# Graph layers on one core: 127 columns for the edge products, sums of squares in PSUM, three of sixteen hidden tiles on ScalarE

**Profile.** How to read it: one execution, slowest core, us unless ns; L and a number is a source line. 1 busy time by engine, 2 the same in 40 slices (tenths; PEclk the granted TensorE clock), 3 DMA queues, 4 the chain that set the end, 5 groups by cost and what they waited for, 6 DMA issues and landing times.

```text
span 3025.4 us, 98521 instructions
## 1 busy us (share of the span) xinstructions
PE 2629.1 (87%) x19792; PEld 2452.4 (81%) x20130; DVE 2573.6 (85%) x10517; ACT 2786.7 (92%) x18627; POOL 2734.8 (90%) x7515
## 2 busy tenths in 40 slices
PE   5888699888888888889888888888898888888897
PEld 4766488888888888888888888888888888888887
DVE  4877399888888888889888888888898888888898
ACT  3888599999999999999999999999999999999998
POOL 2556599999999999999999999999999999999998
PEclk9999799999999999999999999999999999999999
DMA  3343200000000000000000000000000000000000
GB/s 96 112 125 95 62 6 8 8 8 7 8 9 9 8 9 6 8 9 8 9 8 6 9 8 8 9 6 8 9 8 9 8 6 9 8 8 8 6 8 7
DMA packets 117454, 58.04 MB, mean 19 GB/s; under 512 B 32064, under 2 KB 115520, under 8 KB 117056
## 3 DMA queue, kind: packets, MB, share of 16 engines
q1 hardware_dynamic: 117056, 54.69, 6.6%
HBM read 35.78 MB, written 18.87 MB: 18 GB/s over the span
## 4 chain that ended last, share of the span: by engine, by line
ACT 50%; POOL 29%; issue 10%; PE 7%; DVE 2%; DMA 1%; SPq 0%; POOLq 0%; ACTq 0%; DVEq 0%
ACT junk L717 38%; POOL hid L842 28%; ACT hida L708 6%; PE psum L559 4%; ACT sd L725 2%; ACT y L588 2%; PE psum L400 1%; ACT att L625 1%; DVE acc L1099 1%; PE psum L552 1%; DMA c_kept<-c 0%; PE psum L487 0%; POOL fin L848 0%; PE psum L520 0%; PE psum L433 0%
## 5 line engine op out<-in xcount | busy, mean ns | idle before, releaser
L842 POOL TENSOR_SCALAR hid<-ab 128x128 f32<-128x128 f32 x7168 | 2500.2, 368 | 79.8 <-PE psum L559 77.8
L717 ACT ACTIVATE junk<-psum 128x128 f32<-128x128 f32 x8192 | 2396.8, 615 | 68.5 <-PE psum L559 62.2
L717 ACT ACTIVATION_READ_ACCUMULATOR junk<-psum 128x1 f32 x8192 | 2328.8, 548 | 0.0
L1099 DVE SCALAR_TENSOR_TENSOR acc<-psum,wt,acc 128x128 f32<-128x128 f32 x8064 | 2159.1, 335 | 0.0
L559 PE MATMUL psum<-w2c,hid 128*128 128x128 f32 x14336 | 1960.9, 278 | 215.4 <-DVE acc L1099 162.8
L559 PEld LDWEIGHTS psum<-w2c,hid 128*128 128x128 f32 x14336 | 1963.4, 195 | 66.4
L552 PE MATMUL psum<-cb,ones 128*128 128x512 bf16 x1727 | 667.5, 386 | 82.1 <-DVE acc L1099 59.9
L708 ACT ACTIVATE hida<-ab 128x128 f32<-128x128 f32 x1024 | 525.8, 737 | 0.0
L552 PEld LDWEIGHTS psum<-cb,ones 128*128 128x128 bf16 x2048 | 200.8, 98 | 353.9 <-DVE acc L1099 334.2
L1071 DVE RECIPROCAL rs<-sd 128x16 f32<-128x16 f32 x512 | 129.7, 253 | 320.1 <-ACT sd L725 317.0
L725 ACT ACTIVATE sd<-ss,eps_c 128x16 f32<-128x16 f32 x512 | 311.5, 608 | 43.0 <-issue 43.0
(11 more groups left out here) (124 smaller groups left out, 1217.5 us busy)
## 6 DMA issues: line engine op xcount, KB each, us to landing
cb<-c_kept SPq DMA_DIRECT2D x512, 10.5 KB
c_kept<-c SPq DMA_DIRECT2D x48, 128.0 KB, 3.1
xq<-in_x_dram SPq DMA_DIRECT2D x16, 256.0 KB, 2.8
adjq<-in_adj_dram SPq DMA_DIRECT2D x16, 256.0 KB, 2.9
x_all<-in_x_dram SPq DMA_DIRECT2D x16, 256.0 KB, 3.4
adj_all<-in_adj_dram SPq DMA_DIRECT2D x16, 256.0 KB, 3.8
adjr<-in_adj_dram SPq DMA_DIRECT2D x16, 256.0 KB, 2.8
a_kept<-ats SPq DMA_DIRECT2D x16, 256.0 KB, 2.4
```

The costliest lines, as they stand in the source:

```text
L717: last = nc.scalar.activation(junk[:, slot * J + m, :], z_of(c, m), ACT.Square, accum_out=ss[:, slot, m:m + 1])
L842: last = nc.gpsimd.tensor_scalar(hid[:, h % HR, m, :], ab[:, buf, 0, :], BIG, ab[:, buf, 1, j:j + 1], ALU.min, ALU.max)
L1099: nc.vector.scalar_tensor_tensor(out=a, in0=z_of(c, m), scalar=wt[:, slot, m:m + 1], in1=before, op0=ALU.mult, op1=ALU.add).then_inc(s_acc, 1)
```

**Starting point.**

- median of 3 runs: 3032.64 us (3024.51 to 3070.53)
- the profiled execution, time: 3027.22 us
- its span: 3025.4 us
- busy: ScalarE (ACT): 2786.7 us, 92%
- busy: GpSimd (POOL): 2734.8 us, 90%
- busy: TensorE matmul (PE): 2629.1 us, 87%
- busy: VectorE (DVE): 2573.6 us, 85%
- granted TensorE clock, mean: 0.975

**Task.**

```python
def _L3_gnn_ref(x, adj, W1, b1, W2, b2, gamma, beta):       # x (64,128,128), adj (64,128,128)
    hi = jnp.einsum('bsh,hk->bsk', x, W1[:H])
    hj = jnp.einsum('bsh,hk->bsk', x, W1[H:])
    h = jax.nn.relu(hi[:, :, None, :] + hj[:, None, :, :] + b1)
    y = jnp.einsum('bijk,kl->bijl', h, W2) + b2
    y = _layernorm(y, gamma, beta)                          # over l, eps 1e-5
    out = jnp.einsum('bij,bijh->bih', adj, y)
    return out
x = _layernorm(x + _L3_gnn_ref(x, adj, ...), axis=-1)
```

**Change tried.** The second weights, their bias row and the constant rows of the first product are no longer centred by taking off the mean over the 128 output features. Instead a reflection that maps the all-ones direction on the last feature is applied; after it the last column of a centred row is zero, so z keeps 127 columns and the sum of squares stays the same. The running sum is turned back once per graph: its row sum (an accumulator output of the addition at the start of the finish) times a row turnB is added to the scaled result, one more VectorE instruction and one more step of the finish. The 4 columns that each PSUM bank of four tiles now has free hold the sums of squares, which were in the SBUF tile ss; the root reads them from there. ScalarE makes three hidden tiles of sixteen and GpSimd thirteen. ScalarE's order is changed: 16 squares, one ReLU, the root of the same chunk, two ReLUs. VectorE's reciprocal is issued after tile 14 (before: 12) and the weights after tile 15 (before: 14).

```diff
-    INVERT_AT = 12
-    WEIGH_AT = 14
+    INVERT_AT = 14
+    WEIGH_AT = 15
...
-    AJ = 2
+    AJ = 3
     PJ = J - AJ
...
-    RELU_AT = 8
+    W = P - 1
+    S = P ** -0.5
...
+        turnB = sb("turnB", [P, P])
+        fsum = sb("fsum", [P, 1])
...
-        def z_of(c, m, n=1):
-            at = (c % 2) * J + m
-            return psum[:, :, :].rearrange("p k n -> p (k n)")[:, at * P:(at + n) * P]
+        def z_of(c, m):
+            return psum[:, (c % 2) * BANKS + m // BANK, (m % BANK) * W:(m % BANK + 1) * W]
+
+        def z_bank(c, k):
+            return psum[:, (c % 2) * BANKS + k, 0:BANK * W].rearrange("p (j l) -> p j l", j=BANK)
+
+        def ss_of(c, m):
+            at = BANK * W + m % BANK
+            return psum[:, (c % 2) * BANKS + m // BANK, at:at + 1]
+
+        def ss_chunk(c):
+            return psum[:, (c % 2) * BANKS:(c % 2 + 1) * BANKS, BANK * W:BANK * P]
...
-                        nc.tensor.matmul(z_of(c, k * BANK, BANK), ones16[:, :],
-                                         cb[:, c % CR, k * BANK * P:(k + 1) * BANK * P],
+                        rows = cb[:, c % CR, k * BANK * P:(k + 1) * BANK * P].rearrange("p (j l) -> p j l", j=BANK)
+                        nc.tensor.matmul(z_bank(c, k), ones16[:, :], rows[:, :, 0:W],
...
-                            last = nc.tensor.matmul(z_of(c, m), made, w2c[:, :], start=False,
+                            last = nc.tensor.matmul(z_of(c, m), made, w2c[:, 0:W], start=False,
...
-                    last = nc.scalar.activation(junk[:, slot * J + m, :], z_of(c, m), ACT.Square,
-                                                accum_out=ss[:, slot, m:m + 1])
+                    last = nc.scalar.activation(junk[:, slot * J + m, 0:W], z_of(c, m), ACT.Square,
+                                                accum_out=ss_of(c, m))
...
-                nc.scalar.activation(sd[:, slot, :], ss[:, slot, :], ACT.Sqrt, bias=eps_c[:, 0:1], scale=1.0 / P)\
+                nc.scalar.activation(sd[:, slot, :].rearrange("p (k m) -> p k m", k=BANKS), ss_chunk(c), ACT.Sqrt, bias=eps_c[:, 0:1], scale=1.0 / P)\
...
-                        squares(g, c, range(EARLY))
-                        deviation(g - 1, c - 1)
-                        squares(g, c, range(EARLY, RELU_AT))
+                        squares(g, c, range(J))
                     if c + AHEAD < CHUNKS:
-                        relus(b, c + AHEAD, buf)
-                    elif not last:
-                        relus(b + 1, c + AHEAD - CHUNKS, 1 - buf, next_loaded if c + AHEAD == CHUNKS else None)
-                    if not (first and c == 0):
-                        squares(g, c, range(RELU_AT, J))
+                        ahead = (b, c + AHEAD, buf)
+                    else:
+                        ahead = (b + 1, c + AHEAD - CHUNKS, 1 - buf)
+                    wanted = not (last and c + AHEAD >= CHUNKS)
+                    if wanted:
+                        relu(*ahead, 0, next_loaded if c + AHEAD == CHUNKS else None)
+                    deviation(g, c)
+                    if wanted:
+                        for m in range(1, AJ):
+                            relu(*ahead, m)
...
-                    nc.vector.tensor_tensor(fin[:, 0, :], acc[:, 0, :], acc[:, 1, :], ALU.add).then_inc(s_fin, 1)
+                    nc.vector.scalar_tensor_tensor(out=fin[:, 0, :], in0=acc[:, 0, :], scalar=1.0, in1=acc[:, 1, :],
+                                                   op0=ALU.mult, op1=ALU.add, accum_out=fsum[:, 0:1])\
+                        .then_inc(s_fin, 1)
                 if k == 1:
                     dve.wait_ge(s_gam, 2 * b + 2)
+                    nc.vector.scalar_tensor_tensor(out=fin[:, 2, :], in0=turnB[:, :], scalar=fsum[:, 0:1],
+                                                   in1=fin[:, 2, :], op0=ALU.mult, op1=ALU.add).then_inc(s_trn, 1)
...
-            FINISH = {0: 0, 3: 1, 4: 2, 6: 3, 7: 4}
+            s_trn = sem("finish_turned_back")
+            FINISH = {0: 0, 2: 1, 3: 2, 4: 3, 6: 4, 7: 5}
...
-                            a = acc[:, m % 2, :]
-                            before = acc[:, m, :] if c == 0 and m < 4 else a
+                            a = acc[:, m % 2, 0:W]
+                            before = acc[:, m, 0:W] if c == 0 and m < 4 else a
```

More of the change, by code:

```diff
@@ L133, in graph_layers_kernel @@
         junk = sb("junk", [P, 2 * J, P])
-        ss = sb("ss", [P, 2, J])
         sd = sb("sd", [P, 2, J])
@@ L701, in _, with relu @@
             run_layers(act, layers)
-            def relus(b, c, buf, loaded=None):
+            def relu(b, c, buf, m, loaded=None):
                 if loaded is not None:
                     act.wait_ge(s_ab2[buf], loaded)
[L706 to L710, removed]
+                j = c * J + PJ + m
+                made = nc.scalar.activation(hida[:, c % AR, m, :], ab[:, buf, 0, :], ACT.Relu,
+                                            bias=ab[:, buf, 1, j:j + 1])
+                if m == AJ - 1:
+                    made.then_inc(s_hida, 1)
             def squares(g, c, rows):
@@ L730, in finish_deviation @@
                 nc.scalar.activation(fsd[:, 0:1], fmv[:, 1:2], ACT.Sqrt, bias=eps_c[:, 0:1]).then_inc(s_fsd, 1)
-            EARLY = 2
             AHEAD = 2
@@ L752, in _ @@
             for c in range(AHEAD):
-                relus(0, c, 0, 32 if c == 0 else None)
+                for m in range(AJ):
+                    relu(0, c, 0, m, 32 if c == 0 and m == 0 else None)
             squares(0, 0, range(J // 2))
@@ L765, in _ @@
             edge_graph(GRAPHS - 1, 1, None, last=True)
-            deviation(GRAPHS * CHUNKS - 1, CHUNKS - 1)
             finish_deviation(GRAPHS - 1)
@@ L903, in _ @@
             step(nc.vector.tensor_reduce(mean_c[:, 1:2], rowB[:, 1, :], AX.X, ALU.add))
-            step(nc.vector.tensor_scalar(mean_c[:, :], mean_c[:, :], 1.0 / P, None, ALU.mult))
+            step(nc.vector.scalar_tensor_tensor(out=mean_c[:, 0:1], in0=mean_c[:, 0:1], scalar=S,
+                                                in1=e_w2_sb[:, W:P], op0=ALU.mult, op1=ALU.subtract))
+            step(nc.vector.scalar_tensor_tensor(out=mean_c[:, 1:2], in0=mean_c[:, 1:2], scalar=S,
+                                                in1=rowB[:, 1, W:P], op0=ALU.mult, op1=ALU.subtract))
+            step(nc.vector.tensor_scalar(mean_c[:, :], mean_c[:, :], S / (1.0 - S), None, ALU.mult))
+            step(nc.vector.memset(acc[:, :, :], 0.0))
+            step(nc.vector.tensor_scalar(turnB[:, 0:W], gammaB[:, 0:W], -S * S / (1.0 - S), None, ALU.mult))
+            step(nc.vector.tensor_scalar(turnB[:, W:P], gammaB[:, W:P], S, None, ALU.mult))
             step(nc.vector.tensor_scalar(w2c[:, :], e_w2_sb[:, :], mean_c[:, 0:1], None, ALU.subtract))
@@ L1047, in finish @@
                     dve.wait_ge(s_acc, (b + 1) * P)
-                    nc.vector.tensor_tensor(fin[:, 0, :], acc[:, 0, :], acc[:, 1, :], ALU.add).then_inc(s_fin, 1)
+                    nc.vector.scalar_tensor_tensor(out=fin[:, 0, :], in0=acc[:, 0, :], scalar=1.0, in1=acc[:, 1, :],
+                                                   op0=ALU.mult, op1=ALU.add, accum_out=fsum[:, 0:1])\
+                        .then_inc(s_fin, 1)
                 if k == 1:
                     dve.wait_ge(s_gam, 2 * b + 2)
+                    nc.vector.scalar_tensor_tensor(out=fin[:, 2, :], in0=turnB[:, :], scalar=fsum[:, 0:1],
+                                                   in1=fin[:, 2, :], op0=ALU.mult, op1=ALU.add).then_inc(s_trn, 1)
+                if k == 2:
+                    dve.wait_ge(s_trn, b + 1)
                     nc.vector.bn_stats(fst[:, :], fin[:, 2, :]).then_inc(s_fin, 1)
-                if k == 2:
+                if k == 3:
                     nc.vector.bn_aggr(fmv[:, :], fst[:, :]).then_inc(s_fin, 1)
-                if k == 3:
+                if k == 4:
                     dve.wait_ge(s_fsd, b + 1)
                     nc.vector.reciprocal(fsd[:, 1:2], fsd[:, 0:1]).then_inc(s_frd, 1)
-                if k == 4:
+                if k == 5:
                     dve.wait_ge(s_frd, b + 1)
@@ L1086, in edge_graph @@
                         if c == 0 and m < 2:
-                            nc.vector.tensor_scalar(acc[:, 2 + m, :], z_of(c, m), wt[:, slot, m:m + 1], None, ALU.mult)\
+                            nc.vector.tensor_scalar(acc[:, 2 + m, 0:W], z_of(c, m), wt[:, slot, m:m + 1], None, ALU.mult)\
                                 .then_inc(s_acc, 1)
@@ L1092, in edge_graph @@
                                 dve.wait_ge(s_fin, 3 * b - 2)
-                            if c in FINISH and FINISH[c] == 2 and m == FINISH_AFTER and not first:
+                            if c in FINISH and FINISH[c] == 3 and m == FINISH_AFTER and not first:
                                 dve.wait_ge(s_fin, 3 * b - 1)
                             dve.wait_ge(s_acc, b * P + c * J + m - 1)
-                            a = acc[:, m % 2, :]
```

(7 more changed lines are left out.)

**Outcome.** Change in run time: +5.8%.

The changed kernel takes 3206.82 us (3203.17 to 3209.67), the kernel before 3036.01 us: ratio 1.0575, 95% interval 1.054 to 1.0611, slower. It lies outside the predicted range (2850 to 3070 us) and on the other side: slower, where faster was forecast. The profiled span is 3206.5 us; the mean granted TensorE clock went from 0.975 to 0.955.

A forecast was written before the change was run, and what follows sets the result against it. With ScalarE at 4.59 us and GpSimd at 4.66 us a chunk, VectorE was taken to come closest to the limit; expected period 4.80 us. 512 x (4.99 - 4.80) = 97 us less gives 2935 us, range 2850 to 3070.

The forecast's parts named there:

- forecast to save 97 us: Edge stage: the period of a sixteen-tile chunk falls from 4.99 to 4.80 us, over 512 chunks.
- The pauses at the ends of loops stay: Ends of loops: the pauses there were taken to remain as before; no size was given.
- ScalarE's chunk from 4.78 to 4.59 us: ScalarE, edge stage: a third ReLU adds 0.29 us, giving 5.07; sixteen reads save 0.03 us each, giving 4.59 us.
- a ReLU with both operands in SBUF that costs 0.29 us: ScalarE: this ReLU takes more than square and read together, so SBUF access looks dear; used to support the 0.03 us.
- The period before: Edge stage before the change: two ScalarE roots start 4.99 us apart, taken as the period of a chunk.
- The rival that was named: ScalarE: if PSUM reads cost the same or collide, period 5.10 us or more, about 3090 us; slower had chance 0.14.
- GpSimd's term: GpSimd, edge stage: thirteen hidden tiles at 0.349 us are 4.53 us; with scaling and waits a chunk takes 4.66 us.
- VectorE as the next limit: VectorE, edge stage: multiply-adds 4.28 us, reciprocal and weights about 0.37, finish 0.15 per chunk; inversion's latency barely covered.

**Why the prediction was wrong.**

Two steps failed, and each has a run that shows it.

The larger single cost, and the one that took the time out of the range, is a pause in VectorE's loop over graphs. The change made that loop start five instructions later in its code and one instruction longer, and from there on each jump back costs a pause of 3.0 us on average (180.3 us of idle time in 61 pauses). Two runs show it from both sides. The kernel before, with nothing but 12 idle copies ahead of that loop, took 3199.8 us against 3023.6 us. The changed kernel, with nothing but 48 such copies, took 3049.3 us against 3206.8 us. Both times the instruction queue moved 306 packets more in the slow version, 5.0 for each jump back.

The other is the change's own work. It was forecast to save 97 us. With the pauses that depend on the loops' places taken out of both kernels (48 idle copies ahead of VectorE's loop in the changed one, 24 ahead of ScalarE's in the one before) it costs 105 us: 3049.3 against 2943.9 us. ScalarE got a third hidden tile, and the sums in PSUM did not pay for it.

The Trainium skill, "Runtime: NRT & Kernel Launch", section "Instruction fetch mechanics", describes a mechanism that would do this: most engines hold two blocks of 256 instructions, and a taken branch whose target lies outside of them waits for a fetch. The traces agree in kind: worked out from the page's figures, 293 instructions fit in two such blocks only if the loop starts in the first 220 places of one, and the pause is there with a start at 635 or 642 and not at 630 or 683. One packet of the instruction queue moved inside the changed kernel's 2.94 us pause. Where exactly a block begins no run here shows, nor that the loading of a block is what fills the pause.

Point by point:

- The prediction said "The pauses at the ends of loops stay". That step failed: they depend on where each loop lies. What the runs give, term by term, by medians: VectorE's new pause +158 us (3206.8 against 3049.3 us). A second pause of ScalarE at each turn of a pair of graphs, which the change removed by chance: -81 us (the kernel before with ScalarE's loop alone shifted by 24 instructions took 2943.9 us against 3024.9 us). The third tile on ScalarE +90 us (3049.3 us, against 2958.9 us with two tiles and both loops shifted). The rest of the change, new order, finish and sums, +15 us (2958.9 against 2943.9 us). Together +182 us, of which the loops' places make +77 and the change itself +105. Measured +171 us; the sum starts from the kernel before at 3024.9 us, as it ran beside the later runs, and the result from 3036.0 us. The split of the last two terms is rough, since the run with two tiles has a shorter ScalarE loop.
- The prediction took ScalarE's chunk from 4.78 to 4.59 us, with a third ReLU added and 0.03 us saved on each of 16 accumulator reads in PSUM. That term of the sum failed, and with it the sign: the chunk is 5.08 us. The read did get shorter, by 0.05 us, but its square grew by as much; the pair went from 0.250 to 0.246 us. All that PSUM sums bring is 51 us (3049.3 against 3100.7 us with the sums in SBUF) where 16 x 0.03 x 512 = 246 us were counted. The argument was a ReLU with both operands in SBUF that costs 0.29 us. It says nothing on what a one-column target costs in a pipelined pair. Nor is it shown that SBUF makes the ReLU dear: it also takes a bias for each node, which the square does not, and no run took the two apart.
- The period before was taken as 4.99 us from one pair of roots. The median of that trace is 4.91 us, so about 40 us (512 x 0.08) of the forecast saving were not there to be had.
- The rival that was named, ScalarE alone as the limit at 5.10 us a chunk, was right for the period (5.08 us) and foretold 3090 us. With VectorE's pause taken out the time was 3049.3 us. The 40 us between may be ScalarE's second pause, whose 43.0 us of waits are gone in the changed kernel and which was worth 81 us in the kernel before; this was not tested.
- GpSimd's term was right: thirteen tiles at 0.349 us, 2321.6 us busy against 2500.2 us. It was worth nothing, since ScalarE paid for it: GpSimd's waits on TensorE rose from 77.8 to 260.4 us. Before the change the two engines were within 0.1 us of each other, 4.88 and 4.78 us a chunk, so a tile moved over at 0.29 us overloads the one that takes it unless something else there gets cheaper.
- VectorE as the next limit, with its inversion barely covered, didn't come up: its wait for the root fell from 317.0 to 176.8 us, which fits the root's earlier place on ScalarE (no run took that apart).

**What to carry to other kernels.**

Before a change of a few per cent in a kernel with long loops is judged, look for idle time at the first instructions of each loop body, on every engine, in both kernels, put down to "issue" or to an engine that had long been done; if one has it and the other not, shift the loop with some idle instructions in the setup and compare again. Here that alone moved the same kernel between 2944, 3024 and 3200 us, and hid what the change itself did. When two engines are within 2% of each other, a tile moved from one to the other gains only if the receiver gets lighter by the tile's price first, and that saving is read from the distance of starts of the whole pair, not from one half of it.

**What the runs showed of the hardware.**

- The pause at a jump back: 2.5 and 3.0 us on average on VectorE with a loop of 292 and 293 instructions, present with the loop's start at instruction 642 and 635 of the program and absent at 630 or 683. On ScalarE a pause of 1.0 to 2.2 us at the jump back is in the kernel before, with its loop shifted by 24, and in the changed kernel with VectorE's pause removed, with three tiles and with two. A second one of 1.4 us came a few instructions into the loop with starts at 580 and 581, and not with 599, 604 and 605.
- The cost of a pause can exceed its length: the kernel before with VectorE's loop shifted by 12 shows 149.5 us of pauses and loses 176 us. The granted TensorE clock was 0.959 there and 0.955 in the changed kernel, against 0.975 before and 0.985 with the pause removed. After 3.19 us without work eight matmul records took 1.34 us, where they take 1.05 us otherwise.
- ScalarE: a 128x127 square with an accumulator read starts every 0.25 us, whether the sum goes to SBUF (0.16 + 0.09) or to PSUM (0.20 + 0.05); a root of 16 sums holds the engine 0.22 us from SBUF and 0.17 us from PSUM.
